# A vision-transformer tower on one core: transposes of probabilities in a stage apart from their products with the values, and another order of norms and projections around them

**Trace summary.** The page is one execution under the profiler, slowest core; times in us unless marked ns, Lnnn a source line. Parts: engine busy times, 40 slices in busy tenths (PEclk is TensorE's granted clock), DMA queues, the critical chain, the costliest instruction groups (busy, mean ns, idle before and its releaser), DMA issues.

```text
span 798.6 us, 16388 instructions
## 1 busy us (share of the span) xinstructions
PE 733.1 (92%) x6735; PEld 649.1 (81%) x6735; DVE 438.8 (55%) x917; ACT 406.8 (51%) x913; POOL 352.6 (44%) x327
## 2 busy tenths in 40 slices
PE   6887999998998989899999999989999899999995
PEld 4764577776877979899999887768779788999995
DVE  0338435365364484566666634753555845766664
ACT  1467335535354353377777355353553545766642
POOL 3346516463663440155766332536544413355420
PEclk9976899998998898999999999989999999999997
DMA  7221001021311201053445020012212011523300
GB/s 203 80 70 41 2 2 31 9 73 41 99 41 31 70 2 56 1 163 111 138 128 145 13 75 1 2 40 74 68 31 70 6 51 53 143 71 108 101 1 22
DMA packets 36610, 49.21 MB, mean 62 GB/s; under 512 B 6155, under 2 KB 27575, under 8 KB 36023
## 3 DMA queue, kind: packets, MB, share of 16 engines
q1 hardware_dynamic: 33259, 43.49, 18.8%
q10 hardware_dynamic: 3276, 4.67, 1.9%
HBM read 47.70 MB, written 0.45 MB: 60 GB/s over the span
## 4 chain that ended last, share of the span: by engine, by line
PE 65%; DVE 12%; ACT 11%; POOL 6%; issue 3%; DMA 2%; SPq 0%; POOLq 0%; ACTq 0%; DVEq 0%
PE pd L653 35%; PE pa L653 19%; PE ps L653 8%; POOL w L582 3%; PE pa L684 3%; ACT wide L1015 2%; POOL prob L591 1%; DVE prob L1208 1%; ACT pa L1016 1%; DVE rc L1060 1%; ACT wqkv L927 1%; DVE xn L1095 1%; DVE xs L1067 1%; DVE hT L1135 1%; DVE mx L1055 1%
## 5 line engine op out<-in xcount | busy, mean ns | idle before, releaser
L582 POOL TENSOR_TENSOR w<-raw,w 128x384 fp32r<-128x384 f32 x140 | 142.7, 1021 | 124.6 <-ACT w L927 116.7
L653 PE MATMUL pd<-wide,w 128*128 128x264 f32 x1200 | 159.7, 291 | 0.0
L653 PEld LDWEIGHTS pd<-wide,w 128*128 128x128 f32 x1200 | 153.6, 194 | 1.0 <-DVE wide L1231 0.5
L653 PE MATMUL pa<-xs,w 128*128 128x264 f32 x810 | 123.4, 293 | 10.5 <-DVE wide L1231 6.2
L653 PEld LDWEIGHTS pa<-xs,w 128*128 128x128 f32 x810 | 108.7, 193 | 16.0 <-DVE wide L1231 8.2
L591 POOL TENSOR_TENSOR prob<-prob,mx 66x792 f32<-66x792 f32 x36 | 54.9, 1528 | 75.4 <-DVE mx L1055 75.2
L1231 DVE TENSOR_TENSOR wide<-pa,wide 128x264 fp32r<-128x264 f32 x144 | 61.4, 430 | 33.6 <-ACT pa L1016 31.7
L653 PE MATMUL ps<-xs,w 128*128 128x264 f32 x480 | 74.4, 285 | 3.1 <-DVE prob L1208 3.1
L1015 ACT ACTIVATE wide<-pa 128x264 fp32r<-128x264 f32 x144 | 56.7, 394 | 33.3 <-PE pa L653 33.2
L597 POOL TENSOR_TENSOR prob<-prob,rc 66x792 f32<-66x792 f32 x36 | 54.3, 1509 | 36.7 <-DVE rc L1061 36.7
L603 POOL TENSOR_TENSOR rs<-var,exponent 88x3 f32<-88x3 f32 x22 | 18.6, 848 | 115.5 <-DVE var L1077 115.5
(11 more groups left out here) (125 smaller groups left out, 1240.7 us busy)
## 6 DMA issues: line engine op xcount, KB each, us to landing
raw<-in_moe_w_dram SPq DMA_DIRECT2D x16, 576.0 KB, 4.2
raw<-in_moe_w_dram SPq DMA_DIRECT2D x16, 384.0 KB, 3.5
raw<-in_moe_w_dram SPq DMA_DIRECT2D x32, 192.0 KB, 4.0
vtok<-cw_rows ACTq DMA_DIRECT2D x4, 1056.0 KB, 6.1
raw<-in_attn_o_dram SPq DMA_DIRECT2D x4, 576.0 KB, 4.0
raw<-in_ffn_wo_dram SPq DMA_DIRECT2D x4, 576.0 KB, 4.1
vtok<-in_patches_dram SPq DMA_DIRECT2D x2, 768.0 KB, 7.9
raw<-in_attn_q_dram SPq DMA_DIRECT2D x4, 384.0 KB, 3.6
```

Of the source, the lines that this page charges most:

```text
L582: ins = nc.gpsimd.tensor_tensor(low, whole, high.bitcast(F32), ALU.subtract)
L653: return nc.tensor.matmul(out_ap, lhsT, rhs, start=first, stop=last)
```

**Starting point.**

| | us |
|---|---|
| runs | 795.41, 798.39, 814.34 |
| median of the runs | 798.39 |
| profiled execution | 800.37 |
| its span, first to last instruction | 798.6 |
| mean granted clock of PE over the span | 0.943 of full speed |

**Reference program.**

```python
for i in range(4):                       # h: (8, 66, 192)
    nx = t5_layer_norm(h, ln1[i])        # x * rsqrt(mean(x*x)+eps) * w
    q, k, v = nx @ attn_q[i], nx @ attn_k[i], nx @ attn_v[i]      # 12 heads of 64
    attn = softmax(q @ k.T + bias)       # one 66 x 66 matrix for each image and head
    h = h + (attn @ v) @ attn_o[i]
    nx = t5_layer_norm(h, ln2[i])
    y = relu(nx @ ffn_wi[i]) @ ffn_wo[i]                          # 192 -> 768 -> 192
    if i in (1, 3):                      # top 2 of 8 experts, weights cw
        y = y + sum(cw[e] * (gelu(nx @ moe_w1[e]) @ moe_w2[e]) for e in range(8))
    h = h + y
out = h1 + t5_layer_norm(h, ln_f)        # h1: the tower's input
```

**Change tried.** The stage `pv` is cut into two. `tp` waits for the probabilities and transposes both groups; `pv` waits for ScalarE's copies and multiplies with the values at once, so `waiting` and `flush` are gone. `qk` is cut into `("qk", hf, layer, 0)` for the queries and `("qk", hf, layer, 1)` for the keys. The list of stages inside the four layers is written anew around these: `tp` of an image stands ahead of a projection, a norm or a warm stage, and its `pv` behind; `scores_end` comes earlier in three places; in dense layers `scale` of half 0 for `ln1` comes before `o_main` of half 1 instead of after its `fold`; in MoE layers half of `qk` comes before `norm` or `o`, `y_tail` and `y_main` are taken apart, `y_main` of block 1 comes before `scale` of half 1. The warm products of a dense layer stay 28 in number, spread otherwise; those of a MoE layer go from 10 to 18. No weight load or DMA is added, and the `split` stages keep their sequence.

```diff
@@ stages(), line 67
+
+    def qk(hf, layer):
+        yield ("qk", hf, layer, 0)
+        yield ("qk", hf, layer, 1)
@@ stages(), dense layers, line 163
         last = blocks_of(layer) - 1
         if layer not in MOE_LAYERS:
             yield from warm(4)
-            yield ("qk", 0, layer)
+            yield from qk(0, layer)
             if layer == 0:
                 yield ("split", None, "o", 0, 0)
                 yield ("mean", 1, "encoder")
...
                     yield (x[0], 1) + x[1:]
                 yield ("v", 0, layer, b)
             yield from warm(6)
-            yield ("qk", 1, layer)
+            yield from qk(1, layer)
             if layer == 0:
                 yield from split_block(0, 0)
             for b in range(HALF_B):
                 yield from warm(2)
-                yield ("pv", 0, layer, b)
+                yield ("tp", 0, layer, b)
                 if b == 0:
                     yield ("scores_end", 0, layer)
                 yield ("scores", 1, layer, b)
+                yield ("pv", 0, layer, b)
                 yield ("v", 1, layer, b)
-            yield from o(0, layer)
+            yield ("o_tail", 0, layer)
+            yield ("tp", 1, layer, 0)
+            yield ("scores_end", 1, layer)
+            yield ("o_main", 0, layer)
+            yield ("fold", 0, layer, "o")
             yield ("squares", 0, "ln2")
             yield ("pv", 1, layer, 0)
+            yield ("tp", 1, layer, 1)
             yield ("norm", 0, "ln2", layer)
             yield ("pv", 1, layer, 1)
-            yield ("scores_end", 1, layer)
+            yield from warm(2)
             yield ("scale", 0, "ln2", layer)
             yield ("split", None, "qkv", layer + 1, 0)
+            yield ("tp", 1, layer, 2)
+            yield from warm(2)
             yield ("pv", 1, layer, 2)
-            yield from warm(10)
+            yield ("tp", 1, layer, 3)
+            yield from warm(2)
             yield ("hid", 0, layer, 0)
             yield ("split", None, "qkv", layer + 1, 1)
...
             yield ("squares", 0, "ln1")
             yield ("o_tail", 1, layer)
             yield ("norm", 0, "ln1", layer + 1)
+            yield from warm(4)
+            yield ("scale", 0, "ln1", layer + 1)
             yield ("o_main", 1, layer)
             yield ("fold", 1, layer, "o")
             yield ("squares", 1, "ln2")
-            yield ("scale", 0, "ln1", layer + 1)
             yield ("split", None, "o", layer + 1, 0)
             continue

+        yield ("qk", 0, layer, 0)
         yield ("norm", 1, "ln2", layer - 1)
-        yield from warm(4)
-        yield ("qk", 0, layer)
+        yield ("qk", 0, layer, 1)
         yield ("scale", 1, "ln2", layer - 1)
         for b in range(HALF_B):
             yield ("scores", 0, layer, b)
...
             if b in (0, 2):
                 yield ("split", None, "w1" if b == 0 else "w2", layer, 0)
         yield ("hid", 1, layer - 1, 0)
+        yield ("tp", 0, layer, 0)
+        yield ("scores_end", 0, layer)
+        yield ("y_tail", 1, layer - 1, 0)
         yield ("pv", 0, layer, 0)
-        yield ("scores_end", 0, layer)
-        yield from warm(6)
-        yield from y(1, layer - 1, 0)
+        yield ("tp", 0, layer, 1)
+        yield ("y_main", 1, layer - 1, 0)
         yield ("fold", 1, layer - 1, "ffn")
         yield ("squares", 1, "ln1")
         yield ("pv", 0, layer, 1)
+        yield ("tp", 0, layer, 2)
         yield ("norm", 1, "ln1", layer)
         yield ("pv", 0, layer, 2)
+        yield ("tp", 0, layer, 3)
+        yield from warm(2)
+        yield ("scale", 1, "ln1", layer)
         yield ("pv", 0, layer, 3)
-        yield ("scale", 1, "ln1", layer)
         yield from split_block(layer, 1)
+        yield from warm(6)
+        yield ("qk", 1, layer, 0)
         yield from o(0, layer)
         yield ("squares", 0, "ln2")
-        yield ("qk", 1, layer)
+        yield ("qk", 1, layer, 1)
         yield ("norm", 0, "ln2", layer)
         for b in range(HALF_B):
             yield ("scores", 1, layer, b)
...
             if b == 2:
                 yield ("logits", 0, layer)
         yield ("hid", 0, layer, 0)
-        yield ("pv", 1, layer, 0)
+        yield ("tp", 1, layer, 0)
         yield ("scores_end", 1, layer)
         yield ("cw_out", 0, layer)
+        yield ("y_tail", 0, layer, 0)
+        yield ("pv", 1, layer, 0)
+        yield ("tp", 1, layer, 1)
+        yield ("cw_in", 0, layer)
+        yield ("y_main", 0, layer, 0)
         yield ("pv", 1, layer, 1)
-        yield ("cw_in", 0, layer)
-        yield from y(0, layer, 0)
+        yield ("tp", 1, layer, 2)
+        yield from warm(3)
         yield ("pv", 1, layer, 2)
+        yield ("tp", 1, layer, 3)
+        yield from warm(3)
         yield ("pv", 1, layer, 3)
         yield ("hid", 0, layer, 1)
         yield from o(1, layer)
         yield ("squares", 1, "ln2")
+        yield ("y_tail", 0, layer, 1)
         yield ("norm", 1, "ln2", layer)
-        yield ("y_tail", 0, layer, 1)
+        yield ("y_main", 0, layer, 1)
         yield ("scale", 1, "ln2", layer)
-        yield ("y_main", 0, layer, 1)
+        yield from warm(4)
         yield ("logits", 1, layer)
         yield ("hid", 1, layer, 0)
         yield ("split", None, "w1", layer, 2)
@@ group tables, line 450
-        A_GROUPS = {"cproj": 3, "cscores": 2, "ctp": 2, "qk": 2 * KT, "v": 2, "pv": 2}
+        A_GROUPS = {"cproj": 3, "cscores": 2, "ctp": 2, "qk": KT, "v": 2, "tp": 2}
@@ TensorE: values(), context() and flush() go, line 687
-            def values(u, g, bank, ready):
...
-            def context(u):
...
-            def flush():
...
-                if name in D_GROUPS and name != "pv":
-                    flush()
@@ TensorE, qk, line 805
-                    layer = stage[2]
-                    pe.wait_ge(x_ready, x_ready_after(("scale", hf, "ln1", layer)))
-                    flush()
-                    for i in range(2):
-                        pe.wait_ge(chunk_split, chunks_until("qkv", layer, i))
-                        for m in range(KT):
-                            product(bank_a()[:, 0:NT],
-                                    split_pairs(wqkv[:, 0, i], wqkv[:, 1, i], xs[hf], slice(m * 128, (m + 1) * 128)), a_full)
+                    layer, i = stage[2:4]
+                    if i == 0:
+                        pe.wait_ge(x_ready, x_ready_after(("scale", hf, "ln1", layer)))
+                    pe.wait_ge(chunk_split, chunks_until("qkv", layer, i))
+                    for m in range(KT):
+                        product(bank_a()[:, 0:NT],
+                                split_pairs(wqkv[:, 0, i], wqkv[:, 1, i], xs[hf], slice(m * 128, (m + 1) * 128)), a_full)
@@ TensorE, scores and pv, line 826
-                        pe.wait_ge(a_free, groups_after(A_GROUPS, ("qk", hf, stage[2])))
+                        pe.wait_ge(a_free, groups_after(A_GROUPS, ("qk", hf, stage[2], 1)))
+                elif name == "tp":
+                    u = B * (stage[2] + 1) + hf * HALF_B + stage[3]
+                    pe.wait_ge(prob_ready, u + 1)
+                    for g in range(2):
+                        transposes(u, g, bank_a(), a_full)
-                    context(B * (layer + 1) + hf * HALF_B + b)
+                    bank = bank_d()
+                    for g in range(2):
+                        pe.wait_ge(a_free, groups_after(A_GROUPS, ("tp", hf, layer, b)) - 1 + g)
+                        for h in range(g * HG, (g + 1) * HG):
+                            at = DK * (h % 2)
+                            last = mm(bank[at:at + DK, (h // 2) * S:(h // 2 + 1) * S], vtok[0:S, hf * HALF_B + b, h * DK:(h + 1) * DK],
+                                      probT[:, g, h - g * HG, :], True, True)
+                    last.then_inc(d_full, 1)
@@ TensorE, hid, line 867
-                        if m == 1:
-                            flush()
@@ ScalarE, line 1001
-                elif name == "pv":
+                elif name == "tp":
-                    for m in range(2 * KT):
-                        copy_a(qk[:, m // KT, m % KT, :])
+                    for m in range(KT):
+                        copy_a(qk[:, stage[3], m, :])
@@ VectorE, scores, line 1203
-                        dve.wait_ge(a_full, groups_after(A_GROUPS, ("pv", 1 - hf, stage[2] - (1 - hf), b)))
+                        dve.wait_ge(a_full, groups_after(A_GROUPS, ("tp", 1 - hf, stage[2] - (1 - hf), b)))
```

More of the change, by code:

```diff
@@ L685, in transposes @@
                 last.then_inc(full, 1)
-            def values(u, g, bank, ready):
-                pe.wait_ge(a_free, ready)
-                for j in range(HG):
-                    h = g * HG + j
-                    at = DK * (h % 2)
-                    last = mm(bank[at:at + DK, (h // 2) * S:(h // 2 + 1) * S], vtok[0:S, u % B, h * DK:(h + 1) * DK],
-                              probT[:, g, j, :], True, True)
-                if g == 1:
-                    last.then_inc(d_full, 1)
-            waiting = []
```

(13 more changed lines are left out.)

**Estimate beforehand.** TensorE, busy 92% of the span, was taken to lose time only by waiting or half clock. Gains of 22 us less 9 for the clock gave 13: 800.4 to 787.4, less 2.0, about 785.5 us; range 775 to 798.

**Effect.** Change in run time: -1.5%.

The changed kernel takes 788.23 us (median; 787.51 to 791.12) where the kernel before, beside it, takes 798.76: a ratio of 0.985, 95% interval 0.981 to 0.989. In a second comparison, beside later experiments, it was 789.68 us and 0.989 (0.984 to 0.993). The forecast was 785.5, with within 2% the likeliest case. The profiled executions differ by 798.6 - 789.3 = 9.3 us, where the sum said 13.

A forecast was written before the change was run, and what follows sets the result against it.

The forecast's parts named there:

- the sum: Eight stretches of the four layers: 22 us gained without half clock, less 9 for the clock, leaves 13 us.
- the row with clock 0.82: First MoE layer, transposes of half 1 to output projection: 18.65 us before, 15.3 rebuilt; clock to come near 1.0.
- The rebuilt lengths: Each changed stretch re-added from its start at full-clock prices; gains sum to 22 us without any half clock.
- The clock's share: Half clock at spots left in the new order, dense and MoE layers: takes back 9 us, bounds 0 and 26.
- Behind the dense fold: Half clock behind the fold of a dense layer: 0.3 x 2.5 us, twice, 1.5 us.
- The 3.3 us wait: PE waits for GpSimd's root before a dense layer's scale; slow scale and main projection follow: 2.2 us, twice, 4.4.
- The MoE norm: Half clock around the norm of a MoE layer: 0.5 x 1.8 us, twice, 1.8 us.
- The bare 2 us: PE waits for VectorE before the MoE layers' logits; half clock there costs 0.7 us each after slack, 1.4.
- The spells go: Rival: warm and dense products between small ones keep the clock up, whole 22 us comes, 776.5 us; chance 0.25.
- The norm chain is the bound: Rival: copy waits return as waits for roots and splits; only dense layers gain, some 6 us, 792.2; chance 0.18.
- Half clock everywhere: Rival "slower": half clock takes every stretch, costing 26 us against a gain of 22, 802.5 us; chance 0.10.
- The rule weighed: VectorE-GpSimd port lock would slow all three splitting steps, 0.7 us more per MoE layer, 1.4 in all; not adopted.

The follow-up runs named there:

- waits filled: Changed kernel with 18 instead of 4 warm products ahead of the dense layers' scale and 13 instead of 4 ahead of the logits: 782.4 us, 0.974.
- version without the six warm products: Changed kernel with third weight chunk behind the norm, 13 warm products before logits, MoE chunks behind first query-key half, minus six warm products in MoE half 1: 778.86 us.
- the root ahead: Changed kernel with the dense layers' third weight chunk behind the norm of half 0, so GpSimd's root comes before it: 784.77 us, 0.977.
- the later cut: Changed kernel with the MoE layers' two weight chunks cut behind the first query-key half: 786.15 us; with third dense chunk behind norm and 13 warm products before logits: 778.75.

**Why the prediction was right, point by point.**

**The mechanism** stood as put: the wait for copies went (0.8 us, below the 1.5 named), `y` came 18.2 us behind the dense projection (19 named), PE stood 3.1 us twice for the root and 2.0 us twice for VectorE, and the row with clock 0.82 came to 1.00. That the sum came near is in part luck: it is held against one execution of each kernel, and the second one of the changed kernel took 5.1 us more.

**The rebuilt lengths** hold where the clock does: 42.2 for the dense stretch against 42.46 (waits filled, full clock; two errors cancel in it: the hidden block began at 13.5, not 14.4, since the first splitting step took 0.43 us and not 1.14, and PE then waited 0.77 us between the query-key halves for copies, which the sum hadn't); 15.3 against 15.41 and 15.44; 12.4 against 12.45 twice. For the MoE stretch 27.7 was rebuilt; in the execution with filled waits, at full clock in layer 1, it was 28.37 (29.03 from the start of the transposes, less 0.66), because there the first splitting step took 1.29 us too. Put together from the lengths measured at full clock (42.46 for both dense stretches, 28.37 and 28.41 for the MoE one, the others as in the profile after), the gain without half clock is 19.8 us, where the sum had 22.

**The clock's share** was the term that was mis-sized: 9 us put, about 13 measured, both counted from the rebuilt lengths.
- Behind the dense fold: 0.3 x 2.5, twice, 1.5 put. It came once, at some 3.8 us (twice in the second execution). Both size and chance were low, as the same stretch shows without and with the spell (second dense layer, version without the six warm products, then with them; no edit between them touches it):

```profile
506.40:547.54 41.14, 38.31 (x394) 34.70 (x394) 19.64 (x38) 19.44 (x40) 20.16 (x20) 1.00 0.25 68
```

```profile
502.28:547.26 44.98, 42.67 (x394) 38.68 (x394) 19.10 (x38) 19.72 (x40) 20.06 (x20) 0.89 0.23 62
```

- The 3.3 us wait: 4.4 put, 1.5 + 1.7 = 3.2 measured by filling it. In four traces with this wait, eight places, the rest of the stretch behind `y` (20.3 us with the wait filled) took 1.5 us more in five and 2.4 to 2.9 more in three, so the 2.2 put for each lies inside.
- The MoE norm: 1.8 put, 28.99 + 28.97 - 2 x 27.7 = 2.6 measured. In layer 1 VectorE's splits ended at 257.00 and PE, at half clock, began the projection at 257.05 without a wait: both had become the bound, and either alone gives little. So part of the 2.6 is not the clock's: at full clock, with the slow first step, the stretch took 28.4.
- The bare 2 us: 1.4 put, "0.7 each after slack". In this execution there was no slack to spend: 1.8 each, 3.6. I had priced the logits only; the hidden block behind them ran slowly too (10 of its products 2.57 us). But six traces have these two waits of 2.0 us, with the same instructions behind them. In five of the twelve places logits to `y` took 8.1 to 8.2 us, in the other seven 6.7 to 6.8, at a clock of 0.75: 0.3 to 0.4 us over the 6.40 of the filled wait. Layer 1 with the root ahead:

```profile
319.35:326.13 6.78, 6.78 (x42) 6.66 (x43) 4.54 (x26) 3.04 (x11) 0.00 (x0) 0.75 0.01 2
```

The 0.7 put for each lies between; why the spell is long in one place and short in another no run shows.

Together 3.8 + 3.2 + 2.6 + 3.6 = 13, and 22 - 13 = 9, close to the 9.3 by which the spans differ. Of these 9.3, 8.3 lie in the ten stretches and 1.0 outside them. In the second execution of the changed kernel the same stretches lost 5.5 us more.

**The rivals.** "The spells go" failed at the two bare waits that the prediction named against it, and also behind the dense fold and at the MoE norm. "The norm chain is the bound" can't be told from the forecast by the time: 788.2 and 789.7 lie between 785.5 and its 792.2. The rows tell: by it only the dense layers gain, but they won 3.1 us of the 11.7 and the MoE layers 8.6. What it says of the bound is true of the MoE stretch, and in the dense one of the 3.1 us for the root, which the forecast held too. "Half clock everywhere" did not come: the second half of the MoE layers, one of the places counted in it, stayed at 1.00.

**The rule weighed.** The rows with the later cut show two steps at 1.1 us while GpSimd cuts and 0.43 while it is idle, which agrees with the Trainium skill, page SBUF — State Buffer, section Who interferes with whom, on operations with two SBUF inputs. On the cast the rows differ: it took 0.43 us in some places and 1.25 to 1.29 in others, all with the cutting under way. The starts of single pieces tell the two apart. In layer 1 of the changed kernel the cast began at 254.28, between two pieces:

```profile
253.23 1.00 POOL L611 TENSOR_TENSOR w<-raw,w 128x384 fp32r<-128x384 f32 x1 [2.81 <-ACT w L932]
254.31 1.25 POOL L611 TENSOR_TENSOR w<-raw,w 128x384 fp32r<-128x384 f32 x1
```

The cast kept its 0.43 us, and the piece that began 0.03 us behind it took 1.25 instead of 1.00. Where a piece had begun 0.01 to 0.05 us before the cast, the cast took 1.25 to 1.29 (217.20 above; with the waits filled this row, the piece from 251.53, which kept its 1.00):

```profile
251.54 1.29 DVE L1070 CAST xs<-xn 128x528 fp32r<-128x528 f32 x1
```

So in these rows whichever began first kept its time. The prediction had taken the rule to slow all three steps wherever GpSimd cuts, and the row of 0.43 to speak against it. But that cast, too, stood between two pieces: one ended 0.07 us into it, the next began 0.15 us into it and took 1.15 us; the 0.7 us more came only where the piece was first, and not in the profiled execution of the changed kernel.

**Open.** The fall behind the dense fold came in 11 of 12 traces with this order in the second dense layer, and in 1 of 12 in the first, with the same instructions at the same distances. No run here tells why.

**What to carry to other kernels.**

Moving the producer of a copy a stage ahead of its consumer removes the waits for the copy, but part of them comes back: what closes up must be followed to the next in-order queue: here GpSimd's, where a root stood behind weight pieces that nobody needed yet. Price a bare wait of the matrix engine twice, once for itself and once for the work behind it at half clock, the second as a range (0.3 to 1.8 us here behind 2.0 us, 1.5 to 2.9 behind 3.1), and fill or remove it: removing two, filling two and moving a cut together brought as much again as the change, while of these the removal alone, or with the filling, is not clear of noise. A chunk moved out of the way on one engine moves work on others: two of four such moves gave their gain back there.

**What was not expected of the hardware.**

Spells of half clock move the time of one and the same kernel by several us: the two profiled executions of the changed kernel span 789.3 and 794.4 us with equal instructions and mean clocks of 0.948 and 0.938. The difference lies in the changed stretches: the first dense one took 4.0 us more (47.94 against 43.93) and the MoE one of layer 1 1.5 (30.50 against 28.99). And a wait of 2.0 us cost nearly its own length again in the 8 us behind it, 1.8 us, in some places, and 0.3 to 0.4 in others with the same instructions.
